# PE's signals in the attention passes, moved from the last product to a drain behind it

### Which function is being tuned?

```python
def _gat(x, src, dst, W, a_src, a_dst, b, concat, n):
    H, C = a_src.shape
    h = (x @ W).reshape(n, H, C)
    s_src = (h * a_src).sum(-1)
    s_dst = (h * a_dst).sum(-1)
    e = jax.nn.leaky_relu(s_src[src] + s_dst[dst], NEG_SLOPE)
    m = jax.ops.segment_max(e, dst, num_segments=n)
    ex = jnp.exp(e - m[dst])
    denom = jax.ops.segment_sum(ex, dst, num_segments=n)
    alpha = ex / (denom[dst] + 1e-16)
    out = jax.ops.segment_sum(h[src] * alpha[:, :, None], dst, num_segments=n)
    out = out.reshape(n, H * C) if concat else out.mean(axis=1)
    return out + b
...
x = _layernorm(x + _L0_gnn_ref(...))   # edge features, one sum over edges
x = _layernorm(x + _L1_gnn_ref(...))   # _gat four times, C = 16, 32, 16, 64
x = _layernorm(x + _L2_gnn_ref(...))   # five steps of a gated unit
x = _layernorm(x + _L3_gnn_ref(...))   # 16 relations
```

### What was edited?

Three signals of PE move. `eT` (the scores of a group are turned), `mxT` (its weights are turned back) and `tile_mm` (a set of tiles is multiplied) were raised by the last product itself; now a drain of PE stands behind that product and raises them. Nothing else differs.

```diff
--- before.py
+++ after.py
@@ -1096,7 +1096,8 @@
                 t.wait_ge(lists_g[b].sem, l0[b] + 32 * (gi // 2 + 1))
                 t.transpose(ps[7][0:8 * n, 128:256], sdl[:, b, 0:8 * n], ident[:, :])
                 t.wait_ge(packed.sem, pk0 + gi + 1)
-                t.transpose(ps[7][0:8 * n, 0:128], sc[:, b, 0:8 * n], ident[:, :]).then_inc(*eT.one())
+                t.transpose(ps[7][0:8 * n, 0:128], sc[:, b, 0:8 * n], ident[:, :])
+                t.drain().then_inc(*eT.one())
 
             def tensor_turn_back(gi):
 
@@ -1105,7 +1106,8 @@
                 t.wait_ge(logit.sem, lg0 + gi + 1)
                 t.transpose(ps[6][:, 128:128 + r], ml[0:r, :], ident[0:r, 0:r])
                 t.wait_ge(prob.sem, pb0 + gi + 1)
-                t.transpose(ps[6][:, 0:r], et[0:r, b, :], ident[0:r, 0:r]).then_inc(*mxT.one())
+                t.transpose(ps[6][:, 0:r], et[0:r, b, :], ident[0:r, 0:r])
+                t.drain().then_inc(*mxT.one())
 
             def tensor_tile(tile):
                 if tile % 8 == 0:
@@ -1118,7 +1120,7 @@
                     o = pl[i // 4][:, 128 * (i % 4):128 * (i % 4) + 128]
                     mm = t.matmul(o, gbr[:, tile % RT, M * i:M * i + M], oh, start=True, stop=True)
                 if tile % S == S - 1 or tile == NT - 1:
-                    mm.then_inc(*tile_mm.one())
+                    t.drain().then_inc(*tile_mm.one())
 
             def tensor_pass():
                 tensor_turn_scores(0)
```

### What does the profiler show before the change?

The page is one execution under the profiler, slowest core; times in us unless marked ns, Lnnn a source line. Parts: engine busy times, 40 slices in busy tenths (PEclk is TensorE's granted clock), DMA queues, the critical chain, the costliest instruction groups (busy, mean ns, idle before and its releaser), DMA issues. The chain is left out here.

```text
span 10704.4 us, 119568 instructions
## 1 busy us (share of the span) xinstructions
PE 6258.0 (58%) x43869; PEld 5622.7 (53%) x43869; DVE 4114.3 (38%) x8386; ACT 1992.7 (19%) x4948; POOL 6466.1 (60%) x5804
## 2 busy tenths in 40 slices
PE   4666434445455544444456666665899999962222
PEld 3655434444455533444345666664679778932222
DVE  6655433335344452333543343335220221133333
ACT  0000022221233311222223333331010110010000
POOL 5777677776777766777767777775100000027776
PEclk7555567775788766777667777776689888966665
DMA  5555522220333311222134444441469667811111
GB/s 175 178 178 182 61 57 59 58 58 23 98 102 101 102 35 45 59 58 58 29 103 122 121 120 120 122 121 32 181 242 376 241 242 284 334 68 24 24 24 24
DMA packets 451599, 1241.86 MB, mean 116 GB/s; under 512 B 157363, under 2 KB 233140, under 8 KB 411042
## 3 DMA queue, kind: packets, MB, share of 16 engines
q1 hardware_dynamic: 213988, 744.49, 19.5%
q0 software_dynamic: 237024, 489.72, 18.7%
HBM read 1096.42 MB, written 137.35 MB: 115 GB/s over the span
## 5 line engine op out<-in xcount | busy, mean ns | idle before, releaser
L1119 PE MATMUL ps<-pool 128*106 128x128 f32 (+2 forms) x19344 | 2705.5, 311 | 266.3 <-DVE pool L1026 266.3
L1119 PEld LDWEIGHTS ps<-pool 128*106 128x106 f32 (+2 forms) x19344 | 2676.6, 193 | 278.5 <-DVE pool L1026 278.4
L441 POOL DMA_INDIRECT pool<-t,ACC x806 | 871.9, 1082 | 2175.0 <-issue 2175.0
L1077 ACT ACTIVATE ACC<-ps 72x256 f32 (+1 forms) x2418 | 1010.3, 418 | 2272.4 <-PE ps L1119 2059.7
L715 POOL DMA_INDIRECT cnt_d<-pool x806 | 1060.6, 1316 | 545.1 <-PE ps L1296 224.4
L460 PE MATMUL ps<-pool 128*65 128x128 f32 (+1 forms) x3224 | 670.5, 392 | 1226.9 <-DVE pool L1558 704.8
L1099 PE MATMUL ps<-ident,pool 128*128 128x128 f32 (+1 forms) x204 | 96.3, 472 | 2081.3 <-DVE pool L986 2081.3
L460 PEld LDWEIGHTS ps<-pool 128*65 128x65 f32 (+1 forms) x3224 | 597.9, 210 | 1289.9 <-issue 1122.2
L1099 PEld LDWEIGHTS ps<-ident,pool 128*128 128x128 f32 (+1 forms) x204 | 37.0, 182 | 2130.2 <-DVE pool L986 2130.2
L1144 POOL DMA_INDIRECT pool<-d_h,srcT_s x806 | 940.2, 1166 | 245.5 <-issue 230.6
L1144 POOL DMA_INDIRECT pool<-b_h,srcT_s x806 | 897.9, 1114 | 245.5 <-issue 234.6
(11 more groups left out here) (248 smaller groups left out, 6833.4 us busy)
## 6 DMA issues: line engine op xcount, KB each, us to landing
ACC<-cnt_d SPq DMA_DIRECT2D x206, 1600.0 KB, 8.9
pool<-cnt_d SPq DMA_DIRECT2D x104, 1600.0 KB, 8.7
cnt_d<-pool SPq DMA_DIRECT2D x31, 3200.0 KB, 15.4
pool<-key_d SPq DMA_DIRECT2D x62, 832.0 KB, 7.2
pool<-seg_d SPq DMA_DIRECT2D x204, 64.5 KB
pool<-i_x,srcT_s POOLq DMA_INDIRECT x806
cnt_d<-pool POOLq DMA_INDIRECT x806, 2.6
pool<-a_h,srcT_s POOLq DMA_INDIRECT x806
```

Source lines behind the costliest of these rows:

```text
L441: g.indirect_dma_start(out=gb[b][:, k, :], out_offset=None, in_=table, in_offset=bass.IndirectOffsetOnAxis(ap=idx[:, c:c + 1], axis=0)).th ...
L1077: a.activation(win[:, 0:NPL, bass.ds(reg, 128)], pl[0].rearrange("p (i c) -> p i c", c=128), ACT.Copy).then_inc(*(tile_out if last else A) ...
L1119: mm = t.matmul(o, gbr[:, tile % RT, M * i:M * i + M], oh, start=True, stop=True)
```

### How long did it take before?

| what | before |
|---|---|
| median of 3 runs | 10698.05 us |
| profiled execution, its own time | 10705.7 us |
| its span | 10704.4 us |
| PE busy, share of the span | 6258.0 us, 58% |
| DVE busy | 4114.3 us, 38% |
| ACT busy | 1992.7 us, 19% |
| POOL busy | 6466.1 us, 60% |
| mean granted clock of TensorE | 0.719 |

### What happened to the run time?

About level: a run takes 0.16% more time than it did.

The changed kernel takes 10709.87 us (median of 33 runs, 10694.5 to 10722.27) against 10692.36 us for the kernel before in runs beside it (10678.56 to 10707.73). The ratio is 1.0016, with a 95% interval of 1.001 to 1.0021: slower by 17.5 us between the medians, 11 to 22 us by the interval.

The account below looks back on a forecast made before the run. GpSimd's queue of indirect gathers was taken to bound the four attention passes. From 10698 us, about 40 unhidden drains at 0.2 us (8 us), with shifted signals a few us either way, gave 10705 us, range 10680 to 10745.

Parts of the forecast that it names:

- drains that nothing hides: Behind the last gather of each attention pass, about 40 drains at 0.2 us are not absorbed and add 8 us.
- the mechanism: In the four attention passes GpSimd's gathers set the pace, so drains vanish in TensorE's waiting except behind each pass's last gather.
- the body absorbs the drains: Within a pass, at most 10 drains a group, 1.5 to 3 us, vanish in TensorE's 8.5 to 10 us wait.
- The price of a drain: On TensorE, a drain loses the overlap of records and a piece of the next weight load, 0.15 to 0.3 us.
- The number of exposed drains: Behind the last gather, 13 drains in the fourth pass and 7 to 11 in each other, about 40 in all.
- Slower by a lower clock in the body: TensorE's lower clock makes the fourth pass some 41 us against 36.4 a group, about 10930 us; slower by over 0.2%: 0.22.

### Why was the prediction right, with two terms mis-sized?

**The result.** The changed kernel was slower by 0.16% (10709.87 against 10692.36 us). The prediction was no change at the likeliest, 10705 us in a range of 10680 to 10745, with 8 us more for drains that nothing hides. The time lies within the range, and the mechanism held. The size did not: a rise of 7 us was forecast and 17.5 us were measured (11 to 22 by the interval). That 10705 lies so near 10709.87 is in part luck, since the prediction set out from 10698.05 us, the median of 3 runs, and the kernel before took 10692.36 us beside the change.

**The main cause** is the end of each attention pass. Behind the last gather TensorE waits little (in the second pass 2.62 us before and 1.74 us with the change, for the last packed scores), and GpSimd waits for all that TensorE has left, so TensorE's work is on the path. With drains in the last groups alone (74 of 1,618) the kernel took 10704.99 us against 10685.36, ratio 1.0014; with drains everywhere but there it took 10685.33 us, ratio 1.0. The profiles show the same: from the last gather to the next instruction of GpSimd the four passes took 112.5 us before, 122.6 us with the change, 122.3 us with the last groups' drains alone and 109.6 us without these. With 304 drains more in the last three groups of each pass, behind every product but a tile's last, the kernel took 10887.9 us, and these ends 319.2 us.

**That the body absorbs the drains** was right. TensorE's wait for the packed scores fell from 500.8 to 341.8 us in the second pass and from 416.8 to 316.0 us in the fourth, and the gathers that pace the pass never waited for a set (46.0 us in 151 pieces of 0.30 us, the same 0.30 us that issuing costs). With a drain behind every tile of the body, some 3,460 in all, the second pass's gathers still took 1138.1 us (1142.2 before).

**The price of a drain** was put at 0.15 to 0.3 us from the overlap of the records, and the sum took 0.2. At the upper clock it is 0.33 us: sets in the second pass came 1.30 us apart and come 1.63 us apart. What was missed is the weight load behind a drain, which no longer overlaps the products ahead of it. In the changed kernel each set's 12 loads stand alone, with 0.29 us of idle time ahead of them:

```profile
3850.31 1.34 PEld L1121 LDWEIGHTS ps<-pool 128*100 128x100 f32 x12 [0.29 <-issue]
3851.94 1.34 PEld L1121 LDWEIGHTS ps<-pool 128*100 128x100 f32 x12 [0.29 <-issue]
```

**The number of exposed drains** was mis-counted. The prediction gave 7 to 11 for each of the first three passes and 13 for the fourth. The trace of the change has 20 behind the last gather of the second pass, 17 for sets, 2 for the turned weights and one for the scores:

```profile
L1123 PEldq DRAIN  x17: 1346/1510/1510, 3834.1 to 3864.1; - x17
...
L1110 PEldq DRAIN  x2: 293/336/380, 3840.8 to 3857.0; - x2
L1100 PEldq DRAIN  x1: 320/320/320, 3846.6 to 3846.6; - x1
```

Counted so, the passes have 12, 20, 12 and 16, together 60 and not 40. When the last gather starts, TensorE has 34 tiles of the second pass before it: 12 of the third group from the end, 16 of the next and the last 6. The prediction's 11 fit the last 22 alone, those behind the last packed scores. At 0.33 us the 60 would cost 20 us; the ends grew by 10.1 us in this pair of profiles. The forecast of 40 at 0.2 us, 8 us, came near that only because both terms were too small and something gave half of the cost back.

**What gave half of it back** was ACT's pace in the first and the third pass and, in part, the clock in the fourth. In the first pass 12 drains would cost 4.0 us, and the end grew by 0.5 us (in the third by 2.3). ACT needs 1.89 us for the four copies of a set there and starts the next 0.18 us later, with and without drains; first the kernel before, then the changed one:

```profile
2441.76 1.89 ACT L1077 ACTIVATE ACC<-ps 72x256 f32 x4 [1.48 <-PE ps L1119]
2443.83 1.89 ACT L1077 ACTIVATE ACC<-ps 72x256 f32 x4 [0.18 <-ACT ACC L1077]
```

```profile
2433.82 1.89 ACT L1077 ACTIVATE ACC<-ps 72x256 f32 x4 [1.62 <-PEq L1123]
2435.89 1.90 ACT L1077 ACTIVATE ACC<-ps 72x256 f32 x4 [0.18 <-PEq L1123]
```

From the first of these to the last copies of the pass it is 11.03 us before and 11.20 us with the change, so there ACT hides the drains. In the fourth pass the end has 16 drains, 5.3 us, and grew by 2.0 us (43.89 to 45.93). Its windows, of the kernel before and of the changed kernel (columns: length, busy us with instructions of PE, PEld, DVE, ACT and POOL, granted clock, DMA share, GB/s):

```profile
7290.00:7334.00 44.00, 32.24 (x245) 31.53 (x243) 16.58 (x23) 20.06 (x53) 2.05 (x3) 0.84 0.06 13
```

```profile
7309.50:7355.00 45.50, 33.33 (x247) 30.29 (x246) 16.60 (x23) 20.05 (x53) 1.87 (x2) 0.92 0.04 11
```

The granted clock of that end rose from 0.84 to 0.92. How much that gave back is not settled by one pair: three other profiles without drains in that end took 41.7 to 43.2 us for it at a clock of 0.88, and the other two with the change's drains 46.0 and 47.2 us. In the second pass it was 1.00 in both kernels, nothing could be given back that way, and 20 drains cost 5.2 us, 0.26 us each; a few of them fell where TensorE waits for DVE anyway.

**The rivals fell.** Slower by a lower clock in the body was given 0.22 with all else that is slow: the granted clock rose instead, from 0.79 to 0.82 in the second pass and from 0.77 to 0.82 in the fourth, and stayed at 0.72 to 0.73 in the first and the third. It does fall where drains are denser: with one behind every tile of the body, which is every second product in the first and the third pass, to 0.56 and 0.52, and the waiting absorbed even that. The profile of the change suggested another cause, gathers stretched by a later multiplication of DVE, since two gather stretches were 9 us longer in it. Without any drain but with that multiplication 2.9 us later, the second pass's gathers took 1142.0 us, as before; and with the drains in the body alone the kernel took no longer (ratio 1.0) while the four stretches together were 3.1 us longer than before, with the drains in the last groups alone 11.8 us. The stretches differ by that much between single executions, with or without drains. Nor is it the number of instructions: the body's 1,544 drains alone left the time where it was. Nor is it the later signal: with bare drains and the signals on the products again, sets still came 1.66 us apart and the ratio was 1.0021.

**What stays open** is some 7 us. The ends account for 10.1 us in this pair of profiles (8.9 to 14.5 us between any kernel with the last groups' drains and any without), and the medians differ by 17.5 (11 to 22 by the interval). The kernel with the last groups' drains alone shows the same remainder, 19.6 us between the medians (5 to 25 by the interval) for ends 9.8 us longer, so it comes with those drains or lies in the scatter of the profiles. A small share in the body is not excluded, since the interval without the last groups' drains reaches 1.0009.

### What carries over to other kernels?

A synchronizing instruction on an engine that waits for others costs nothing until the waiting ends, so count it where the supply of work has run out: behind the last transfer of each pass, with all groups that are still in the pipeline there, not only the last. Then ask which engine paces that stretch: where another copies results more slowly than the drained engine makes them, the drains stay hidden there too. Price it by the distance between two signals with and without it, not by the overlap of two records, because what follows it (a weight load) loses its overlap too. And before a stretch that is some us longer in one profile is explained, look at the same stretch in a kernel that cannot have the cause.

### What did the runs show of the hardware?

- A drain of TensorE between products cost 0.33 us at the upper clock and 0.41 us at the lower, whether it carried the signal or not (sets 1.63 and 1.66 us apart, 1.30 without).
- Sparse drains went with a higher granted clock in the body (0.79 to 0.82 in the second pass with one behind every 6 products, 0.86 with one behind every 3), while TensorE's wait for the scores fell there from 500.8 to 341.8 and 204.4 us. Dense drains went with a lower one: 0.56 and 0.52 in the first and the third pass with one behind every 2 products (0.72 and 0.73 without), and 0.50 for 137 us with one behind every product but a tile's last. The 0.50 is the lower of two levels. The Trainium skill (TensorE: Matmul & The Clock Gate, Part 1: The HAM clock gate) states that the clock gate has two states, 1.2 and 2.4 GHz, and is set by how busy the engine has been of late. The profiles agree on the two levels, with 0.50 in that stretch and 1.00 at the end of the second pass. The busy share of TensorE's records does not show which one comes: 114.67 of 137 us at 0.50, against 32.24 of 44 us at 0.84 in the kernel before.
- Products followed by drains look longer in the records: line 1121 was busy 2835.6 us for the same 19344 records, 130 us more than before.
